# Three subtractions per head of a latent attention, from VectorE to GpSimd

**Trace summary.** How to read it: one execution, slowest core, us unless ns; L and a number is a source line. 1 busy time by engine, 2 the same in 40 slices (tenths; PEclk the granted TensorE clock), 3 DMA queues, 4 the chain that set the end, 5 groups by cost and what they waited for, 6 DMA issues and landing times.

```text
span 3126.4 us, 45483 instructions
## 1 busy us (share of the span) xinstructions
PE 2898.9 (93%) x15278; PEld 2462.6 (79%) x15278; DVE 1614.6 (52%) x3198; ACT 1258.1 (40%) x2940; POOL 1133.9 (36%) x896
## 2 busy tenths in 40 slices
PE   4899999989999989888999998799999989999999
PEld 2687777768888868676888885577777768888888
DVE  4877777752222233354555555677777772222222
ACT  2444444433333225444555552344444442333332
POOL 4333443325555512143111110433443334545554
PEclk6999999979999989898999998899999989999999
DMA  4010000101111110011111100010000011111111
GB/s 129 24 31 24 23 25 29 37 28 50 55 49 55 35 54 1 7 64 40 36 35 35 32 30 10 20 29 30 23 23 28 26 40 43 49 56 51 54 53 40
DMA packets 52702, 117.71 MB, mean 38 GB/s; under 512 B 7658, under 2 KB 16938, under 8 KB 51751
## 3 DMA queue, kind: packets, MB, share of 16 engines
q1 hardware_dynamic: 52644, 116.95, 12.2%
HBM read 115.09 MB, written 1.84 MB: 37 GB/s over the span
## 4 chain that ended last, share of the span: by engine, by line
PE 73%; DVE 14%; issue 6%; ACT 3%; POOL 1%; DMA 1%; SPq 0%; DVEq 0%; ACTq 0%; POOLq 0%
PE bank L542 54%; PE bank L685 6%; DVE turned L1335 4%; PE bank L673 2%; PE bank L583 2%; DVE nmax L1370 2%; DVE qb L1335 2%; DVE x L1313 1%; PE bank L557 1%; PE bank L753 1%; ACT sq L967 1%; DVE ctx_lo L1390 1%; DMA rope_r<-in_tabs_r 1%; PE bank L938 1%; PE bank L720 1%
## 5 line engine op out<-in xcount | busy, mean ns | idle before, releaser
L1313 DVE TENSOR_TENSOR x<-x,bank 128x448 f32<-128x448 f32 x632 | 383.2, 616 | 204.7 <-PE bank L542 202.1
L1025 ACT ACTIVATE probs<-bank,nmax 112x375 f32<-112x375 f32 x384 | 221.0, 576 | 550.9 <-DVE nmax L1370 550.9
L542 PE MATMUL bank<-x_hi,ws_gu_hi 128*128 128x448 f32 x1120 | 416.6, 372 | 2.4 <-DVE xn L1288 2.4
L542 PE MATMUL bank<-x_lo,ws_gu_hi 128*128 128x448 f32 x1120 | 415.0, 370 | 0.0
L1665 POOL TENSOR_TENSOR qb<-qb,turned 128x448 f32<-128x448 f32 x192 | 224.5, 1184 | 410.0 <-DVE turned L1335 410.0
L542 PE MATMUL bank<-x_hi,ws_gu_lo 128*128 128x448 f32 x992 | 362.6, 366 | 0.0
L685 PEld LDWEIGHTS bank<-probs_t,kv_r 125*128 125x128 f32 x2304 | 309.1, 191 | 59.1 <-issue 50.8
L1486 DVE TENSOR_TENSOR hid<-silu,bank 128x448 f32<-128x448 f32 x124 | 77.1, 622 | 532.5 <-PE bank L542 532.5
L685 PE MATMUL bank<-probs_t,kv_r 125*128 125x112 f32 x2304 | 316.7, 273 | 0.5 <-DVE ctx_lo L1390 0.5
L1370 DVE TENSOR_REDUCE nmax<-bank 112x1 f32<-112x375 f32 x384 | 208.3, 542 | 206.9 <-PE bank L542 204.0
L1722 POOL TENSOR_TENSOR hid<-hid,share 128x448 f32<-128x448 f32 x124 | 140.5, 1154 | 364.1 <-ACT share L979 364.1
(11 more groups left out here) (188 smaller groups left out, 6278.6 us busy)
## 6 DMA issues: line engine op xcount, KB each, us to landing
w_gu<-in_L_gu SPq DMA_DIRECT2D x62, 512.0 KB, 3.9
w_dn<-in_L_dn SPq DMA_DIRECT2D x31, 512.0 KB, 3.9
w_vo<-in_L_vo SPq DMA_DIRECT2D x48, 320.0 KB, 2.9
w_q<-in_L_q SPq DMA_DIRECT2D x48, 256.0 KB, 3.2
w_kc<-in_L_kc SPq DMA_DIRECT2D x48, 192.0 KB, 2.3
w_qk<-in_L_qk SPq DMA_DIRECT2D x48, 128.0 KB, 3.4
w_dn<-in_dn SPq DMA_DIRECT2D x8, 513.0 KB, 3.5
w_gu<-in_up SPq DMA_DIRECT2D x16, 256.0 KB, 3.0
```

The costliest lines, as they stand in the source:

```text
L542: mm = pe.matmul(out, w[a], v[b], start=(k == 0 and m == 0), stop=(k == len(ws) - 1 and m == (2 if len(w) == 2 else 1)))
L1025: act.activation(probs[:, b % 2, :], bank[4 + b % 2][0:S, 0:L], ACT.Exp, bias=nmax[:, b:b + 1], scale=1.0, accum_out=psum_e[:, b:b + 1]).t ...
L1313: return dve.tensor_tensor(x[:, c, half(h)], x[:, c, half(h)], psum, ALU.add)
```

**Timings so far.**

| what | before |
|---|---|
| time, median of 3 runs | 3125.6 us (3125.5 to 3131.18) |
| span of the profiled execution | 3126.4 us |
| TensorE busy with matmuls | 2898.9 us (93%) |
| VectorE busy | 1614.6 us (52%) |
| ScalarE busy | 1258.1 us (40%) |
| GpSimd busy | 1133.9 us (36%) |
| chain that ended last | PE 73%, DVE 14%, issue 6%, ACT 3%, POOL 1% |

**Task.**

```python
q_hk = (hidden_q @ Wq.T).reshape(Bv, Sv, H, K)
q_big = jnp.einsum('bshk,hkq->bshq', q_hk, w_kc_q)
q_big = _apply_rope(q_big, sin_q[None, :, None, :], cos_q[None, :, None, :])
kv_r = _apply_rope(kv_c, sin_k[None], cos_k[None])
q_r = jnp.einsum('bshq,hqr->bhsr', q_big, W_qr)
k_r = jnp.einsum('bld,hdr->bhlr', kv_r, W_kr)
scores = jnp.einsum('bhsr,bhlr->bhsl', q_r, k_r)
attn = jax.nn.softmax(scores, axis=-1)
ctx_c = jnp.einsum('bhsl,bld->bhsd', attn, kv_r)
ctx_lat = jnp.einsum('bhsd,hkd->bhsk', ctx_c, w_kc_kv)
ctx = ctx_lat.transpose(0, 2, 1, 3).reshape(Bv, Sv, H * K)
return ctx @ Wo.T
```

**Patch.** VectorE's function `low_turned` and its call in the loop of slots are taken out; GpSimd calls its own `low_turned` for both halves, right after its additions of that half and ahead of the split of the next head's query weights and of the two low queries. The number of subtractions, their operands and their results are the same, and so are all other orders of work.

```diff
-                    def low_turned(chunks):
-
-                        for c in chunks:
-                            dve.wait_ge(qb_hi, 6 * (p + ropes_at[n]) + 3 + c + 1)
-                            dve.tensor_tensor(qbs[1][:, c, half(1)], qb[:, c, half(1)], qbs[0][:, c, half(1)].bitcast(F32),
-                                              ALU.subtract).then_inc(qb_split[1], 1)
-
...
-                        if rope and p is not None and HIGH_AFTER.get(b - 1, (0,))[0] == 1:
-                            low_turned(HIGH_AFTER[b - 1][1])
...
                             add_turned(h, "b", (0, 1))
                             add_turned(h, "c", (2,))
-                            if h == 0:
-                                low_turned(h, (0, 1, 2))
+                            low_turned(h, (0, 1, 2))
                     if more:
                         low_query_weights(p + n * HEADS + 1)
                     low_query(0)
```

**After the run.** Run time stayed within half a per cent, up by 0.43%.

The changed kernel took 3140.51 us (median of 5 runs, 3139.34 to 3142.0) against 3125.6 us (3125.14 to 3131.18, 5 runs): a ratio of 1.0043, with a 95% interval of 1.0031 to 1.0056. It is slower by 14.9 us. The spans of the two profiled executions differ by 12.3 us (3138.7 and 3126.4).

What follows compares the result with a forecast made beforehand. It took nearly gapless TensorE to bound the heads, losing time only to late operands. About 6 us for 30 heads plus 4 us for both stages' first heads made 10 us: 3135 us predicted, range 3126 to 3143.

Steps and rivals of the forecast that it cites:

- The last folded product waits for the third low part: Steady heads of both rotary stages: GpSimd's third subtraction ends at about 260.93, so TensorE starts 0.1 to 0.2 us later.
- The next head's first scores wait for the low query behind GpSimd's queue: Steady heads: low query ends at about 263.45, scores began at 263.38; both waits 0.1 to 0.3 us per head, 0.2 likeliest.
- The first head of each stage loses 2.1 us: First head of both stages: GpSimd runs three 1.15 us subtractions in a row, about 2.1 us later each, 4 us together.
- Nothing else changes: All other stages: never stated; the sum of 10 us has no term for them.
- The way to the other side: Rotary heads: freed VectorE shortens normalisations and bank releases, 0.3 us per head, 9 us, to 3119 us; over 0.2% faster: 0.08.

**Why the time was right and its sum was not.**

The main cause of the measured 14.9 us, by the profiled executions, is a lower TensorE clock in a stage that the change does not touch; the heads that it does touch lost 3.7 us. Of the 12.3 us by which the profiled spans differ, the two rotary stages, which hold these heads, account for the 3.7. The plain attention accounts for 7.7, with TensorE at half clock for 21.7 us instead of 7.4 in one stretch and the same work. That the loss in the heads set off the longer stretch is shown only in part, as told below. The gated layers give back 2.2 and take 2.1, also at another clock (0.72 against 0.77 in the first 60 us of the one, 0.75 against 0.69 in the first 55 us of the other), and 0.9 lies ahead of the first layer norm's squares, where the executions of all ten kernels scatter from 13.9 to 15.6 us. The 2.6 us between 12.3 and 14.9 come from the choice of execution: the profiled span of the kernel before (3126.4 us) is longer than its median time (3125.6), that of the changed kernel 1.8 us shorter than its time (3138.7 and 3140.51).

Point by point:

- *The last folded product waits for the third low part (the result of the third subtraction), 0.1 to 0.2 us a head.* Right. A head took 35.03 us against 34.90. The low part was ready 1.22 us after its high part instead of 1.08, GpSimd's 1.15 us against VectorE's 0.61 outweighing its earlier start. With the third subtraction alone put back on VectorE a head took 34.87 us; with all on VectorE but the third started 0.14 us later, 35.04 us.
- *The next head's first scores wait for the low query behind GpSimd's queue.* Right that it ends late, wrong that it adds. The low query did end late, at 264.68 us, but the scores began at 264.80: the first wait had already moved them, and from the folded product to the scores it was 2.50 us as before (2.51). What the sum counted for both waits together, 0.2 us a head and 6 us for 30 heads, measured 0.13 us a head and 3.7 us.
- *The first head of each stage loses 2.1 us.* Wrong. (The durations that it names, three of 1.15 us less 0.57 and 0.61, give 2.3.) With the subtractions on GpSimd in those two heads alone the ratio was 1.0001 (0.9991 to 1.0011, so at most 3.4 us); in the profiled execution the first rotary stage was 1.2 us longer than before and the last 0.3 shorter. In the changed kernel's first stage VectorE, freed of its wait for the high parts, did the context's work earlier: the low part of the context began at 72.6 us instead of 79.8. But seven of its small operations (125x192) now ran beside GpSimd and took about 1.3 us each instead of 0.35, so that it ended its work on the context as late as before. The maximum of the first head's scores stands behind this work in VectorE's list and came at 95.13 us against 95.04. The 4 us were counted on a path that did not set the end.
- *Nothing else changes.* This was the step that failed most, and it was not written down: the sum took all other stages to be as long as before. They were longer by 7.7 us together, beside the 0.9 us at the start, and the two gated layers and the plain attention differed with the clock alone. That the measured 3140.5 us came near the predicted 3135 and inside its range (3126 to 3143) was in good part luck: a loss that was counted and did not come (4 us for the first heads, 2 for the others) stood against a larger one that came uncounted.
- *The way to the other side, that 1.8 us freed on VectorE per head speeds TensorE.* It did not: with two of the three subtractions gone from VectorE and no lateness, a head gained 0.03 us. Nor was VectorE freed by so much: with all three gone its busy time fell by 11.4 us over the whole span, 0.4 us a head; beside GpSimd's added work its normalisations of the probabilities alone took 26.8 us more in all (261.4 against 234.6). (The 3119 us do not follow either: 9 us off 3125.6 are 3116.6.)

That the clock is tied to the change and not to chance is shown in part. In the profiled executions the plain attention took 203.75 to 204.06 us in the three kernels that had GpSimd's late third subtraction in the steady heads of the first rotary stage, and 196.06 to 196.97 us in the seven that had not. But one of the seven had heads as late (35.04 us, the third subtraction held back on VectorE) and took 196.68 us. What separated the three from the seven is the moment at which the clock first fell in that layer, 6.8 to 7.3 us after the layer's first square against 5.8 to 6.6; the two nearest were 0.2 us apart, with the same work on all engines around the fall. Heads of 35.02 to 35.04 us came with falls after 6.1 to 7.3 us, so their lateness alone does not fix that moment. The last gated layer took 572.9 to 573.1 us in the four kernels with heads of 35.02 us or more in the rotary stage ahead of it, whichever engine was late, and 570.6 to 571.1 in the other six.

Besides, the same kernel differs from one execution to the next: delaying the first gated layer by 4.1 us, with no head touched, left three of ten executions at 3130 us and put six at 3138. Whether the change makes the low clock more likely, or its five executions fell together, is not settled: the changed kernel had a mean clock of 0.957 or 0.958 of full speed in all five, the same change without the two first heads in three of ten, the kernel before in 14 of 69.

The Trainium skill, page "TensorE: Matmul & The Clock Gate", section "What's actually happening", says that the clock has two levels, 1.2 and 2.4 GHz, and that its points of change vary from run to run because they do not restart with the kernel. The rows agree on the levels (windows of 2 us just before and behind the fall in the changed kernel's plain attention have a granted clock of 1.00 and 0.50), and the spread of executions of one kernel, 3129.6 to 3138.6 us, fits the second part.

The Trainium skill, page "GPSIMD Engine Reference", section "Elementwise — side-by-side cycle accounting", gives GpSimd about twice VectorE's time for the same addition of two tensors. Here it is 1.15 against 0.61 us, 1.9 times, so the trace agrees. The ratio cost a head time only in the third subtraction; the two others were as slow and cost it nothing.

**What to carry to other kernels.**

An operation can go to a slower idle engine for nothing as long as its result is ready before the consumer's turn; price each one by the moment its last operand exists and the moment its result is wanted. Here two had microseconds to spare and the third had none, so moving the first two alone left the heads shorter by 0.03 us. (That kernel still took 0.1% more in all, 1.0011 with an interval of 1.0001 to 1.002, for which no cause was found.)

Where a kernel has stages with a half-idle TensorE, cut both profiles by stage and look at the granted clock before explaining a difference: a stage that nobody touched can be the largest term, and then many executions of each kernel have to be compared, not one of each.

**What the runs showed of the hardware that was not expected.**

A stage of 196 us varied by 7.7 us through the length of one stretch at half clock (7.4 or 21.7 us). It came after a stretch of 13 us at full clock in which TensorE was busy for 11 us, and a layer norm of 20 us ahead of that in which it was busy for 12. Once the drop had come, TensorE was busy throughout in both cases (7.38 of 7.40 us, 21.70 of 21.70). Which of the two it was went with the moment of the first fall in the layer norm: the latest with the short drop fell 6.6 us after the first square, the earliest with the long one 6.8. In another kernel a delay of 4.1 us in an unrelated layer came with about 8 us more in six of ten executions.

VectorE's normalisation of the probabilities (112x375) took 0.41 us when GpSimd was idle and 1.29 us when it began while GpSimd subtracted (262.18 to 263.47 us, low query weights), both in one head after the change:

```profile
259.37 0.41 DVE L1378 TENSOR_SCALAR probs<-probs,prec 112x375 f32<-112x375 f32 x1
...
262.38 1.29 DVE L1378 TENSOR_SCALAR probs<-probs,prec 112x375 f32<-112x375 f32 x1
```

Its mean rose from 611 to 681 ns with the change, and this was off the path: the transposition that reads the second of them comes in the next head, at 268.94 us. An extra VectorE multiplication with both operands in on-chip memory (112x448) took 4.63 us instead of 0.63 beside GpSimd's two subtractions of 128x1024, which ended 0.5 us before it. The Trainium skill, page "Trainium Architecture — The Big Picture", section "What this means for kernel authors", says that VectorE and GpSimd share a pair of ports to the on-chip memory under an exclusive lock; the durations here agree with that.
